# Value products on two 64-column halves of TensorE, and a division in token-major layout, in a two-layer transformer kernel

## What was changed

Weights of a value product become 64 columns: 32 for values and 32 for constants. In the first attention the two heads of a pair write rows 0 to 63 and rows 64 to 127 of one bank, all 512 query columns each. In the second the two query pairs do so, and one bank collects two key heads (a "quad") and no longer four. The accumulated bank is copied to `raw` by ScalarE, turned by TensorE to token-major (128 tokens by 128), divided on VectorE with one reciprocal for each token and head, turned back by TensorE and copied by ScalarE to where the output projection reads it. The first three quads of the second attention do the first of these steps inside its loop. `PR` is used as ten slots in the first attention. The eight modulation sums of kinds 1 and 2 of the second layer move from before the first attention's division to after it: four behind the normalisation that follows, four ahead of the one after that.

```diff
-            parts += [(1, kind, c) for kind in (1, 2) for c in range(CH)]
...
             norm(1, x, [f"y0.{q}" for q in range(TT)])
+            modulation(1, 1)
...
+            modulation(1, 2)
             modulation(1, 5)
...
-            def values0(h, kt, halves):
-
-                if h == 0 and kt == 0:
+            def values0(p):
+
+                s, kt = PAIRS0[p]
+                if p == 0:
                     drained(pe, "v0")
-                drained(pe, f"e0.{h * TT + kt}")
-                at = PAD + (kt * H0 + h) * P - h * HD0
-                for j in halves:
-                    job = f"pv0.{j}"
-                    if h == 0 and kt == 0:
-                        free(pe, job)
-                    o = kt * N + j * N // 2
-                    mm = pe.matmul(bank(job)[:, 0:N // 2], vals[:, at:at + P], PR[:, h % 2, o:o + N // 2],
-                                   start=(h == 0 and kt == 0), stop=(h == H0 - 1 and kt == TT - 1))
...
+                    free(pe, "pv0")
+                last = p == len(PAIRS0) - 1
+                for j in range(2):
+                    h = 2 * s + j
+                    unit = ORDER0.index((h, kt))
+                    drained(pe, f"e0.{unit}")
+                    at = PAD + (kt * H0 + h) * HALF - s * HD0
+                    mm = pe.matmul(bank("pv0")[j * HALF:(j + 1) * HALF, :], vals[:, at:at + HALF], slot(unit), start=(p == 0), stop=last)
+                mm.then_inc(fill("pv0") if last else s_pv, 1)
...
+            for j in range(2):
+                drained(pe, "pv0", 1 - j)
+                free(pe, f"nt0.{j}")
+                for q in range(2):
+                    mm = pe.transpose(bank(f"nt0.{j}")[:, q * P:(q + 1) * P], raw[:, (2 * j + q) * P:(2 * j + q + 1) * P], ident[:, :])
+                mm.then_inc(fill(f"nt0.{j}"), 1)
...
+            def normalise(job, blocks, heads, dsts, turn):
+
+                n, w = 2 * blocks * heads, VALS // heads
+                src = bank(job)[:, 0:blocks * P].rearrange("p (b h d) -> p b h d", b=2 * blocks, d=w)
+                rec = srec[:, turn, 0:n].rearrange("p (b h) -> p b h", h=heads)
+                filled(dve, job)
+                dve.reciprocal(rec, src[:, :, heads:, 0]).then_inc(drain(job), 1)
+                drained(dve, job, len(dsts))
+                each = 2 * blocks // len(dsts)
+                for i, dst in enumerate(dsts):
+                    b = slice(i * each, (i + 1) * each)
+                    dve.tensor_tensor(dst, src[:, b, 0:heads, :], rec[:, b, :, None].to_broadcast([P, each, heads, w]), ALU.mult)                        .then_inc(drain(job), 1)
...
+            def values1(kh, kt):
+
+                quad, j = kh // PER1, kh % PER1
+                job = f"pv1.{quad}"
...
                 for pr in range(2):
                     o = KOFF[kt] + pr * 2 * KW[kt]
-                    mm = pe.matmul(bank(job)[:, kt * P:N], vals[:, at:at + P], PR[:, kh % 2, o:o + 2 * KW[kt]],
-                                   start=(j == 0 and kt == 0), stop=(j == HEADS1 - 1 and kt == TT - 1))
...
+                    mm = pe.matmul(bank(job)[pr * HALF:(pr + 1) * HALF, kt * P:N], vals[:, at:at + HALF], PR[:, kh % 2, o:o + 2 * KW[kt]],
+                                   start=(j == 0 and kt == 0), stop=done)
...
+            drained(pe, "nt1.2")
             pe.wait_ge(s_wog, 1 + CH)
...
+            drained(pe, "ob1.0")
+            projected(0, 0)
+            for j in range(UT):
+                raw_turned(f"nt1.3.{j}", 1 - j, "pv1.3", j * TT // UT, TT // UT)
+            projected(1, 0)
+            for j in range(UT):
+                drained(pe, f"nt1.3.{j}")
+                turned_back(f"ob1.1.{j}", j * TT // UT, TT // UT)
+            for u in range(UT):
+                drained(pe, f"ob1.1.{u}")
+                projected(u, 1)
```

More of the change, by code:

```diff
@@ L46 @@
 HALF = P // 2
-HEADS1 = HALF // HD1
-PAD = HALF - HD0
+VALS = HALF // 2
+PER1 = VALS // HD1
+QUADS = KV // PER1
+PAD = VALS - HD0
+SLOTS = 10
 KW = [NQ - OWN * kt for kt in range(TT)]
@@ L61 @@
 UNITS0 = H0 * TT
+ORDER0 = [(h, kt) for h in range(2) for kt in range(TT)] + \
+         [(2 * s + j, kt) for s in range(1, H0 // 2) for kt in range(TT) for j in range(2)]
+PAIRS0 = [(s, kt) for s in range(H0 // 2) for kt in range(TT)]
+PAIR_AT = {ORDER0.index((2 * s + 1, kt)): p for p, (s, kt) in enumerate(PAIRS0)}
 LAG = 2
-LATE = 2
 BETWEEN0 = [(3, "mx", 1), (6, "mx", 2), (7, "gate", 0, 0), (11, "gate", 0, 1), (14, "mx", 3), (15, "mod", 0, 3),
             (19, "mod", 0, 4), (22, "mx", 4), (23, "mod", 1, 0)]
+NORM1 = {16: 0, 28: 1, 40: 2}
+RAW1 = {14: 0, 26: 1, 38: 2}
+BACK1 = 32
 UNITS1 = KV * len(KM1)
@@ L94, in job_table @@
         add(f"mx0.{which[0]}" if what == "mx" else f"{what}{which[0]}.{which[1]}", "T")
[L95 removed]
+    add("pv0", "A", 2)
+    for j, bank in enumerate(("K2", "K0")):
+        add(f"nt0.{j}", bank, 3)
+    for j, bank in enumerate(("X0", "K1")):
+        add(f"ob0.{j}", bank)
     add("mod1.1", "T"), add("gate1.0", "T")
[L97 removed]
+    for q, bank in enumerate(("X1", "X2", "K2", "A")):
         add(f"y0.{q}", bank)
[L99 removed]
+    for c, bank in enumerate(("X0", "K0", "K1", "X1")):
         add(f"t1.{c}", bank)
[L101 to L102 removed]
+    add("ar0.0", "X2", 2), add("ar0.1", "K2", 2)
+    for q, bank in enumerate(("A", "K1", "K0", "X0")):
         add(f"y1.{q}", bank)
@@ L105, in job_table @@
     add("gate1.1", "T")
-    for c, bank in enumerate(("X2", "K0", "X1", "K1")):
+    for c, bank in enumerate(("X2", "K2", "X1", "A")):
         add(f"t2.{c}", bank)
[L108 to L111, removed]
+    add("k1", "K1", 2), add("q1.0", "K0", 2), add("v1", "T")
+    add("sk1.0", "X0", 2), add("sq1.0.0", "X2"), add("sq1.0.1", "X1")
+    add("sk1.1", "K2", 2), add("sq1.1.0", "K1"), add("sq1.1.1", "K0")
+    add("q1.1", "A", 2)
     for n in range(STEPS * len(QM1)):
@@ L120, in job_table @@
             add(f"{what}{which[0]}.{which[1]}", "T", 2 if what == "sk" else 1)
-    add("pv1.0.0", "A", 4), add("pv1.0.1", "X2", 4)
-    add("pv1.1.0", "X0", 4), add("pv1.1.1", "X1", 4)
+    for quad in range(QUADS - 1):
+        bank = ("A", "X2")[quad % 2]
+        add(f"pv1.{quad}", bank), add(f"nt1.{quad}", bank, 2)
+        if quad % 2:
+            add(f"ob1.{quad // 2}", bank)
+    add("pv1.3", "X2", 2)
+    for u, bank in enumerate(("X0", "X1")):
+        add(f"nt1.3.{u}", bank, 2)
+    for u, bank in enumerate(("A", "K2")):
+        add(f"ob1.1.{u}", bank)
     add("y2.0", "K0"), add("y2.1", "K1")
@@ L362, in _ @@
             sp.dma_start(wv1[:, :, :], chunks(t["wv1"])).then_inc(ld["kvq1"], 16)
-            sp.dma_start(wo1[:, :, :], chunks(t["wo1"])).then_inc(ld["wo1"], 16)
+            wo_rows = t["wo1"].rearrange("(pr a half p) n -> pr p half a n", pr=2, a=2, half=2)
+            for pr in range(2):
+                for half in range(2):
+                    sp.dma_start(wo1[pr * HALF:(pr + 1) * HALF, 2 * half:2 * half + 2, :], wo_rows[pr, :, half]).then_inc(ld["wo1"], 16)
             for i in range(3, 6):
@@ L600, in _ @@
             for u in range(UNITS0):
-                h, kt = u // TT, u % TT
-                if kt == 0 and h >= 2:
-                    act.wait_ge(s_pv, h - 1)
+                if u >= SLOTS:
+                    act.wait_ge(s_pv, freed0(u - SLOTS))
                 filled(act, f"e0.{u}")
-                act.activation(PR[:, h % 2, kt * N:(kt + 1) * N], bank(f"e0.{u}")[:, :], ACT.Exp).then_inc(drain(f"e0.{u}"), 1)
+                act.activation(slot(u), bank(f"e0.{u}")[:, :], ACT.Exp).then_inc(drain(f"e0.{u}"), 1)
                 between(BETWEEN0, u, modulation, gate_sum, maxima0)
+            filled(act, "pv0")
+            for j in range(2):
+                half = slice(j * N // 2, (j + 1) * N // 2)
+                copy(raw[:, half], "pv0", bank("pv0")[:, half])
+            for j in range(2):
+                half = slice(j * N // 2, (j + 1) * N // 2)
+                filled(act, f"ob0.{j}")
+                copy(oT0[0:HALF, half], f"ob0.{j}", bank(f"ob0.{j}")[0:HALF, 0:N // 2])
             normalised(1, x)
-            modulation(1, 1)
             for c in (0, 2):
                 modulated(1, c)
-            gate_sum(1, 0)
             act.wait_ge(s_lg, 1)
             act.activation(lg[:, :, 0:NMAP], lg[:, :, 0:NMAP], ACT.Exp).then_inc(s_ex, 1)
+            modulation(1, 1)
             filled(act, "w1")
             copy(hwT[:, :, :].rearrange("p t n -> p (t n)"), "w1", bank("w1")[:, :])
+            gate_sum(1, 0)
             normalised(2, x)
@@ L653, in maxima1, with raw_sums, turned_back @@
                 copy(QS[STACK:P, g, pr, :, :].rearrange("p t n -> p (t n)"), job, bank(job)[STACK:P, :])
+            def raw_sums(quad, parts=1):
+                job, w = f"pv1.{quad}", N // parts
+                filled(act, job)
+                if quad:
+                    filled(act, f"nt1.{quad - 1}")
+                for i in range(parts):
```

(109 more changed lines are left out.)

71 lines of the change are left out of this document (26 added, 45 removed).

## The computation

```python
mod = (_silu(L0_c) @ L0_wmod).reshape(L0_c.shape[0], 6, 1, -1)
...
h = _layernorm(x, axis=-1) * (1 + ca) + sa
x = x + ga * _L0_attn_ref(h, ...)      # 8 heads of 8, 512 tokens
h = _layernorm(x, axis=-1) * (1 + cb) + sb
x = x + gb * _L0_ffn_ref(h, ...)
...
x = x + ga * _L1_attn_ref(h, ...)      # 32 query heads on 8 key heads of 16, causal over 512 tokens
...
x = x + gb * _L1_ffn_ref(h, ...)
```

## Where the time went without the edit

| | before |
|---|---|
| three timed runs | 261.34, 261.19, 258.95 us (median 261.19) |
| span of the profiled execution, slowest core | 257.8 us (cores from 248.8 to 257.8) |
| TensorE busy | 229.4 us, 89% |
| VectorE busy | 171.4 us, 66% |
| GpSimd busy | 109.7 us, 43% |
| ScalarE busy | 94.9 us, 37% |
| DMA | 22.97 MB, mean 89 GB/s |
| TensorE records of value products, first attention (L1103) | 39.3 to 86.3 us |
| TensorE records of value products, second attention (L1329) | 161.6 to 225.8 us |

### One profiled run, no edit

One profiled execution on the slowest core, in us unless ns is written; L12 is line 12 of the kernel. 1 busy time (PEld: TensorE's weight loads), 2 busy tenths in 40 slices (PEclk: granted clock), 3 DMA queues, 4 the chain that ended last, 5 costly groups with the idle time before them and its releaser, 6 DMA issues. The chain is left out here.

```text
span 257.8 us, 3161 instructions; the slowest of 8 cores (248.8 to 257.8 us)
## 1 busy us (share of the span) xinstructions
PE 229.4 (89%) x1092; PEld 167.8 (65%) x1092; DVE 171.4 (66%) x375; ACT 94.9 (37%) x166; POOL 109.7 (43%) x125
## 2 busy tenths in 40 slices
PE   0769988999989599988979849999989999999995
PEld 0756756878878349856648737576656565548782
DVE  5972578999694983597732786679675940495442
ACT  7322572544446023300334412556435466202010
POOL 8520000099999333591599999000820000002800
PEclk9985999999999965999999967999999999999999
DMA  5989300467619970002930000600000000000002
GB/s 112 285 201 322 146 0 1 150 199 252 204 23 298 281 294 2 0 4 45 369 74 0 3 0 0 203 4 0 0 0 3 0 1 0 3 0 0 4 0 81
DMA packets 15214, 22.97 MB, mean 89 GB/s; under 512 B 1949, under 2 KB 5021, under 8 KB 15198
## 3 DMA queue, kind: packets, MB, share of 16 engines
q1 hardware_dynamic: 15198, 22.77, 28.5%
HBM read 21.72 MB, written 0.52 MB: 86 GB/s over the span
## 5 line engine op out<-in xcount | busy, mean ns | idle before, releaser
L668 ACT ACTIVATE PR<-K 128x512 f32<-128x512 f32 (+2 forms) x48 | 24.8, 524 | 22.5 <-PE K L1311 22.2
L1329 PE MATMUL X<-PR,vals 128*128 128x512 f32 (+3 forms) x96 | 32.5, 442 | 0.1
L767 DVE SCALAR_TENSOR_TENSOR wsum<-wmod,silu,wsum 128x512 f32<-128x512 f32 x36 | 31.7, 881 | 1.0
L409 POOL TENSOR_TENSOR vareps<-mv,epscol 128x1 f32<-128x1 f32 x14 | 2.8, 202 | 65.3 <-DVE mv L708 65.3
L1309 PE MATMUL K<-QS,KS 128*128 128x512 f32 (+2 forms) x48 | 25.8, 545 | 0.0
L605 ACT ACTIVATE PR<-K 128x512 f32<-128x512 f32 x32 | 19.1, 597 | 13.9 <-PE K L1089 13.3
L423 POOL TENSOR_SCALAR gsign<-gate 128x512 bf16<-128x512 f32 x4 | 8.5, 2117 | 36.0 <-ACT gate L538 36.0
L809 DVE TENSOR_REDUCE mcol<-X 128x1 f32<-128x512 f32 x32 | 21.5, 684 | 2.0 <-PE X L1071 1.9
L1288 PE MATMUL X<-KS,QS 96*128 96x512 f32 (+1 forms) x64 | 20.6, 392 | 1.4 <-DVE mcol L930 0.8
L930 DVE CUSTOM_DVE_ANT_0 war<-X,maskq 128x384 f32<-128x384 f32 (+3 forms) x32 | 15.0, 488 | 7.9 <-PE X L1288 7.8
L912 DVE RECIPROCAL sums<-X 64x256 f32<-64x256 f32 x6 | 10.6, 1760 | 13.3 <-PE X L1329 13.0
(11 more groups left out here) (261 smaller groups left out, 538.4 us busy)
## 6 DMA issues: line engine op xcount, KB each, us to landing
wmod<-in_wmod SPq DMA_DIRECT2D x10, 1024.0 KB, 7.7
wmod<-in_wmod SPq DMA_DIRECT2D x8, 256.0 KB, 7.8
x<-in_x SPq DMA_DIRECT2D x4, 256.0 KB, 5.2
wbase<-in_wbase SPq DMA_DIRECT2D x1, 1024.0 KB, 12.8
wq<-in_wq SPq DMA_DIRECT2D x1, 1024.0 KB, 10.9
wo<-in_wo SPq DMA_DIRECT2D x1, 1024.0 KB, 14.9
wbase<-in_wW SPq DMA_DIRECT2D x1, 1024.0 KB, 7.7
wq<-in_wQK SPq DMA_DIRECT2D x1, 1024.0 KB, 5.5
```

The source lines that it names most:

```text
L668: act.activation(PR[:, kh % 2, o:o + w], bank(f"e1.{u}")[:, 0:w], ACT.Exp, scale=HD1 ** -0.5)\
L767: dve.scalar_tensor_tensor(out=wsum[:, n % 2, :], in0=w, scalar=f, in1=wsum[:, n % 2, :], op0=ALU.mult, op1=ALU.add).then_inc(s_mstep if c ...
L1329: mm = pe.matmul(bank(job)[:, kt * P:N], vals[:, at:at + P], PR[:, kh % 2, o:o + 2 * KW[kt]], start=(j == 0 and kt == 0), stop=(j == HEADS ...
```

## Expected

TensorE was taken to bound both attention stages. From 261.2 us, less 16 (overlap), 5 and 2.5 (divisions), plus 2 (turns) and 2 (moved sum), came about 242 us, range 231 to 257.

## On the chip

Change in run time: +1.1%.

| | before | after |
|---|---|---|
| median of 20 timed runs | 260.31 us | 262.07 us |
| ratio after/before, 95% interval | | 1.0113 (1.0078 to 1.0149) |
| span of the profiled execution, median of the 8 cores | 253.3 us | 255.3 us |
| TensorE busy, slowest core | 229.4 us | 221.3 us |
| VectorE busy, slowest core | 171.4 us | 151.5 us |

The change made the kernel 1.1% slower. (The ratio leaves out disturbed runs, so it is not the quotient of the medians.)

A forecast was written before the change was run, and what follows sets the result against it.

The forecast's parts named there:

- The halves overlap by a quarter, 16 us: Value products of both attentions, 63.6 us: only one product's second pass runs beside the next one's first, saving 16 us.
- TensorE bounds both attentions, so what the products give up reaches the end: Both attentions: TensorE busy 10.00 of 10 and 11.86 of 12 us; savings reach the end if VectorE and GpSimd keep up.
- a limit of some 10 us on the first attention: First attention: GpSimd works until 85.8 us, so this stage can gain hardly more than 10 us.
- The second division, alone on the path: 5 us less: End of second attention: division alone from 222.49 to 231.51 us should become about 4 us, 5 us less.
- The first division: 2.5 us less: End of first attention: TensorE ends at 86.7 us, statistics begin at 92.63 after a late reciprocal; 2.5 us less.
- Turns: 2 us more: Second attention: its additional turns cost about 2 us.
- One moved sum in front of the second layer norm: 2 us more: Ahead of the second normalisation: a moved modulation sum costs about 2 us more.
- The strongest way to the other side: no overlap, and 0.2 us at each of 96 switches, 265 us: Whole/half array switches drain TensorE, eating the divisions' 7.5 us; ends near 265 us; slower by over 1% given 0.07.

## Afterwards

### Why the prediction was wrong

The prediction was 242 us (231 to 257) and faster; the kernel got 1.1% slower. **The main cause of the measured loss is the place of the eight moved modulation sums.** In the kernel before they lay ahead of the first attention's division, where VectorE had time for them: with them there, the changed kernel's first attention and projection took the same 69.8 us as without. Moved, four stand between the first layer norm and the modulated tiles that the router products need, four in front of the next layer norm, and both are places where everything waits for VectorE. The stretch from the first router product to the second layer's first key product grew from 26.5 to 31.5 us; with the sums put back, and nothing else, it took 26.2 us and the whole kernel 0.994 (0.989 to 0.999) of the time before. **That little outweighed these 5 us is the second half of the answer:** the products became some 24 us cheaper, but the first attention with the projection behind it got only 2.1 us shorter (71.8 to 69.8) and the second 0.1.

Step by step:

- *The halves overlap by a quarter, 16 us.* Too low. Two products on the two halves overlap in full: a pair at 512 columns takes 1.01 us, before 1.72, at 128 columns 0.37 and 0.43. Each is half of the time before plus about 0.15 us.
- *TensorE bounds both attentions, so what the products give up reaches the end.* This is the step that failed. It was read from a share of busy time, with VectorE and GpSimd named as a proviso and then only GpSimd worked out, as a limit of some 10 us on the first attention. The sum also put the changes between whole and half array at nothing.
  - First attention, about +0.5 us instead of a gain: the order on VectorE puts modulation multiply-adds between the maxima, and on core 0 one of them waits 3.1 us for the load of its weights. In the kernel before VectorE waited as long (3.6 us), but TensorE then waited 0.5 us for the last maxima. Now it waits 4.0 us and goes on at a mean granted clock of 0.64, with pairs of value products of 1.97 us among those of 1.08. On the one core that kept a clock of 1.00 through this stage it took 55.5 us, against 58.8 to 60.5 us before at that clock; the other seven had 0.84 to 0.97. With those loads left out, and nothing else, the stage took 53.6 us and not 60.6, the wait on core 0 was 1.1 us and the clock 1.00.
  - Second attention, -0.1 us: each value group now changes TensorE from the whole array to halves and back, and the next key product's weights, which used to be loaded under the value product, are loaded after it. In a key head without maxima products the value products gave 1.5 us; keys and masks took back 0.5 and turns 0.5; 0.55 us were left. With the groups issued two and two, for half the changes, the second attention took 76.7 us and not 79.5. That is 0.19 us net for each of the 15 changes there and back that it saves, and an estimate of 0.24 to 0.27 us without that run's new waits for ScalarE.
  - Three more things took from the second attention. In the heads with maxima TensorE on core 0 waited for VectorE's maxima 4.0 us in all, before 1.0; with VectorE relieved of most of its work in both kernels, heads 2 to 4 together gained 1.5 us from the change. In that pair the first head lost 1.0 us on core 0, where eight of its query products ran at a granted clock of 0.50 (3.48 us, against 1.89 us at 1.00). And two value groups that the kernel before had held back moved ahead of the last key product; in the kernel before the last 12 of 20 held-back records ran beside the division, where a saving could not reach the end. How the gain of some 12 us that the second attention's products gave up splits among all these stays open.
- *The second division, alone on the path: 5 us less.* The division was sized about right (9.0 to 4.8 us), its worth wasn't: eight records of output projection stand behind it and no longer four (3.70 us against 1.98), so the stage gave 2.5 us.
- *The first division: 2.5 us less.* It gave none: 2.6 us from the value products to the projection before, 3.4 us after (with VectorE relieved in both kernels 0.7 and 3.4). The long reciprocal went, and a copy, two turns and their hand-overs between three engines came.
- *Turns: 2 us more.* About right: inside the heads 0.41 + 0.41 + 0.36 + 0.41, or 1.6 us.
- *One moved sum in front of the second layer norm: 2 us more.* The right mechanism at under half its size, since the group behind the first layer norm was given no price. The four instructions of a group take 2.8 to 3.2 us in a row. On core 0 the way from the first layer norm's last statistics to the last router logits grew by 1.8 us, and from there to the second layer norm by 1.7.
- *The strongest way to the other side: no overlap, and 0.2 us at each of 96 switches, 265 us.* The time came near, by another way. The overlap is full. But the switches do cost: by the estimate above 0.12 to 0.14 us each, or some 11 us for the 45 groups of value records in both attentions.

### What to carry to other kernels

A busy engine shows where work is, not which work is worth shortening: before a saving on it is counted, follow the other engines' fixed order in the same stage to what would end last then, here maxima behind a 3.1 us wait for a load, and a weight load that lost its cover. Side work for an engine belongs where that engine waits anyway; the same eight instructions cost next to nothing ahead of the division and 5 us on the way from a layer norm to the products that need it. Splitting the array pays per column (half of the time) and costs per change (here about a quarter of a microsecond there and back), so put many long half-array products in a row. And read a stage core by core: a median over cores at different granted clocks hid a gain of some 4 us in the first attention.

### What the runs showed of the hardware that was not expected

- Two float32 products on the two column halves ran in step through both of their records, 1.08 us for four records of 512 columns, as long as one whole-array product of two records. From start to the next instruction a pair took half of the time of two whole-array products plus about 0.15 us, at 512, 384, 256 and 128 columns alike.
- The weight load of a whole-array product was not hidden under half-array products (217.92 us, after records that began at 217.13), while it was under whole-array ones (205.44 us, under records of 204.95 to 206.03).
- A 4.0 us wait of TensorE was followed by a mean granted clock of 0.64 between 73 and 90 us on core 0, part of the time on the lower of its levels of 1.2 and 2.4 GHz, with records nearly twice as long. Without the later loads the wait was 1.1 us and the clock 1.00; the stage on that core was 9.9 us shorter (63.5 to 53.6), more than the 2.9 us that this wait lost.
